# One more table selected on TensorE and one fewer gathered, in a recommendation kernel: embedding rows, pairwise products and a three-layer head

## The chip, the cores and the metric

The kernel runs on one core of one Trainium2 chip. The metric is the device time of one execution in microseconds (us); the time before is the median of three runs. The trace is of one further execution, taken by the hardware profiler; its times count from the start of its span.

Engines in the profile: PE is TensorE's matmul side and PEld its weight loads, DVE is VectorE, ACT is ScalarE, POOL is GpSimd, SP is SyncE, and SPq its queue, which issues DMAs.

## What is computed

Batch 2048, 27 embedding tables of 128 columns. One table has 125000 rows, eight have 12500, twelve have 1250 and six have 1000. For each sample one row of each table is looked up, all 351 pairwise dot products of the 27 rows are formed, 16 dense features are put behind them, and a head of three layers follows.

```python
e = stack([tbl_f[ids[:, f]] for f in range(27)], axis=1)     # 2048 x 27 x 128, float32
z = einsum('bfd,bgd->bfg', e, e)[:, TRIL_I, TRIL_J]          # 351 pairs
h = concatenate([z, dense_ctx], axis=1)                      # 367
h = maximum(h @ W_top1 + b_top1, 0)                          # 512
h = maximum(h @ W_top2 + b_top2, 0)                          # 256
y = h @ W_top3                                               # 2048 x 1
```

## The kernel before, in words

The batch goes through in eight chunks of 256 samples (`CHUNK`), each of two tiles of 128. Features come in two ways.

Gathered features: GpSimd issues one indirect DMA per feature and tile (L314, 128 rows of 512 bytes), 20 for tile 0 and 19 for tile 1 of a chunk, 20 and 20 in the last; 313 in all. TensorE turns (transposes) them four at a time into the PSUM buffer `ps_t` (`turn`, L363), of which there is one, and ScalarE copies them into `feats` (L508). After such a copy ScalarE stages the ids of the same turn of the next chunk (`stage_ids`, L535), on which the gathers of the next chunk wait.

Selected features: the smallest tables stay in SBUF, 125 rows of a block on 125 partitions (8 blocks for 1000 rows, 10 for 1250). Each is split into two parts, `table_hi` (a rounded copy by ScalarE, `make_hi`, L513) and `table_lo` (the rest, by VectorE, L651). VectorE makes one-hot matrices by comparing the ids, which a DMA has spread over all partitions (`ids_rep`, L252), with row numbers (`make_one_hot`, L597), in sets of up to 5 blocks of 256 samples, in a ring of `SET_RING` = 5 buffers. TensorE multiplies: two matmuls per block, hi and lo, into `ps_s` (`select`, L351 and L353), and ScalarE copies the result to `feats` (L508). Seven tables are selected for both tiles. The eighth, `SHARED`, is gathered for tile 0 and selected for tile 1 (width 128); in the last chunk it is gathered for both. A chunk so has 15 sets.

`product` (L379): 8 groups of 32 samples per chunk, 16 matmuls each, into one of two PSUM buffers. ScalarE and VectorE each copy half of a group into `blocks` (two copies each, L508 and L502), and a product waits until the group two before it is copied by both. SP then issues 13 small DMAs that pack `blocks` into `packed` (L262), and `layer1`, `layer2`, `layer3` (L394, L403, L411) run on it a chunk later. Layer1 goes in two halves of 12 matmuls. The PSUM halves that the layers write lie in the banks of `ps_s`, so a layer waits until the last select before it is copied.

Order. Every engine has its own instruction stream, written out by hand: TensorE, ScalarE and VectorE walk the lists `STEPS_0`, `STEPS_1`, `STEPS`, `STEPS_LAST` (L95 to L114). In `STEPS` layer1 of chunk k - 1 stands among the products of chunk k, and layer2 and layer3 of chunk k - 2 after select 6. VectorE makes the first `AHEAD` = 5 sets of the next chunk one by one behind products 1 to 5 (L632) and the rest at the head of the chunk (L627). SP's stream is: the ids, ids spread for chunk 0, the eight raw tables, the weights, then per chunk: wait until all one-hots of chunk k are made, spread the ids of chunk k + 1 (4 pieces of 2 tables), the dense rows, wait for `blocks`, pack. The last chunk is packed by tile, on SP and POOL, and its layers run per tile (`last1` to `last3`).

At the start the raw tables land in memory that is used later: tables 0 and 1 in `gathered[:, 1]`, the others in `blocks`. So the first gathers of tile 1 wait for two `table_lo` (L308).

## Time and profile before

| | before |
|---|---|
| median of 3 runs (lowest, highest) | 439.09 us (437.64, 444.4) |
| time of the profiled execution | 441.61 us |
| its span in the trace | 439.7 us |
| PE busy | 364.0 us, 83% |
| POOL busy | 305.2 us, 69% |
| DVE busy | 239.0 us, 54% |
| ACT busy | 216.5 us, 49% |
| mean granted TensorE clock | 0.965 |
| moved by DMA | 38.10 MB, mean 87 GB/s |

Busy time is the sum of an engine's instructions. Matmuls are pipelined, so the time of one is longer than the step from one to the next; costs below are taken from one start to the next. An engine's idle time is put down to the instruction or DMA that ended it, in brackets behind the row. The granted clock is the share of TensorE's full 2.4 GHz; 0.5 is its other level, 1.2 GHz.

### The profile page before, as it was taken

The numbers are of one execution on the slowest core, as the hardware profiler recorded it, in microseconds if no ns is written. First come the engines' busy times: TensorE is split into PE (matmuls) and PEld (weight loads), VectorE is DVE, ScalarE is ACT, GpSimd is POOL, SyncE is SP. The second block draws the span as 40 slices with busy tenths as digits, with TensorE's granted clock in tenths as the row PEclk, the third lists the DMA queues.
The fourth block names the chain that finished last, engine by engine and source line by source line (L and its number), as shares of the span: only waits on it lengthen the run. The fifth ranks groups of instructions, "written<-read, shape, count | busy, mean of one in ns | idle before, by whom it ended". The sixth has DMA issues, their size and how long they took to land.

```text
span 439.7 us, 7893 instructions
## 1 busy us (share of the span) xinstructions
PE 364.0 (83%) x2829; PEld 349.5 (79%) x2829; DVE 239.0 (54%) x284; ACT 216.5 (49%) x396; POOL 305.2 (69%) x337
## 2 busy tenths in 40 slices
PE   0034407959998999999999999999999969999986
PEld 0034407959988999999999999999899869989986
DVE  1047543269626953696359735973589235934331
ACT  2012225635556654756465636663657336546631
POOL 6757756777777777777777777777777777777220
PEclk9999957969999999999999999999999969999999
DMA  3644552342224237323642283239413551222000
GB/s 78 140 142 142 173 165 72 89 117 66 77 81 121 71 82 104 89 70 78 77 115 66 78 94 104 62 81 85 114 53 83 81 122 54 72 68 55 22 20 1
DMA packets 26080, 38.10 MB, mean 87 GB/s; under 512 B 7611, under 2 KB 19631, under 8 KB 26063
## 3 DMA queue, kind: packets, MB, share of 16 engines
q1 hardware_dynamic: 15727, 17.19, 19.9%
q0 software_dynamic: 10336, 20.68, 17.7%
q8 instruction: 11, 0.18, 0.2%
q14 instruction: 6, 0.05, 0.0%
HBM read 34.85 MB, written 0.01 MB: 79 GB/s over the span
## 4 chain that ended last, share of the span: by engine, by line
PE 44%; POOL 20%; DMA 14%; SPq 8%; issue 8%; DVE 3%; ACT 3%; POOLq 0%; DVEq 0%; ACTq 0%
POOL gathered L314 20%; PE ps_g L379 13%; DMA blocks<-tbl_dram 7%; PE ps_s L351 7%; PE ps_s L353 7%; SPq L267 7%; PE ps_s L394 5%; PE ps_t L363 4%; DMA gathered<-tbl_dram,ids_now 3%; PE ps_s L403 3%; DMA ids_rep<-ids_selected_dram 3%; ACT feats L508 2%; DVE one_hot L597 1%; DVE blocks L502 1%; PE ps_s L444 1%
## 5 line engine op out<-in xcount | busy, mean ns | idle before, releaser
L314 POOL DMA_INDIRECT gathered<-tbl_dram,ids_now x313 | 298.2, 953 | 106.2 <-issue 92.3
L597 DVE TENSOR_TENSOR one_hot<-ids_rep,ps_r 125x1280 fp32r<-125x1280 int32 (+1 forms) x119 | 145.2, 1266 | 40.9 <-DMA ids_rep<-ids_selected_dram 31.5
L351 PE MATMUL ps_s<-one_hot,table_hi 125*128 125x256 f32 (+1 forms) x534 | 136.3, 295 | 36.3 <-DVE one_hot L597 30.7
L351 PEld LDWEIGHTS ps_s<-one_hot,table_hi 125*128 125x128 f32 x534 | 104.9, 196 | 37.4 <-issue 31.8
L353 PE MATMUL ps_s<-one_hot,table_lo 125*128 125x256 f32 (+1 forms) x534 | 131.8, 286 | 0.0
L379 PE MATMUL ps_g<-feats 128*123 128x104 f32 x1024 | 121.2, 275 | 5.6 <-DVE blocks L502 3.4
L379 PEld LDWEIGHTS ps_g<-feats 128*123 128x123 f32 x1024 | 117.8, 193 | 7.5 <-issue 5.6
L502 DVE COPY blocks<-ps_g 27x208 f32<-27x208 f32 x128 | 74.1, 579 | 64.0 <-PE ps_g L379 62.2
L353 PEld LDWEIGHTS ps_s<-one_hot,table_lo 125*128 125x128 f32 x534 | 104.8, 196 | 0.0
L508 ACT ACTIVATE blocks<-ps_g 27x208 f32<-27x208 f32 x128 | 74.7, 584 | 56.8 <-PE ps_g L379 56.0
L508 ACT ACTIVATE feats<-ps_t 128x512 f32<-128x512 f32 x80 | 87.2, 1090 | 28.8 <-PE ps_t L363 27.7
L363 PE MATMUL ps_t<-ident,gathered 128*128 128x128 f32 x313 | 49.8, 282 | 23.9 <-ACT feats L508 19.7
L508 ACT ACTIVATE feats<-ps_s 128x256 f32<-128x256 f32 (+1 forms) x63 | 38.4, 609 | 52.6 <-PE ps_s L353 51.9
L363 PEld LDWEIGHTS ps_t<-ident,gathered 128*128 128x128 f32 x313 | 37.7, 146 | 26.7 <-issue 25.3
L394 PE MATMUL ps_s<-packed,w_sb 128*128 128x256 f32 x168 | 38.8, 379 | 0.7 <-ACT feats L508 0.7
L394 PEld LDWEIGHTS ps_s<-packed,w_sb 128*128 128x128 f32 x168 | 30.8, 190 | 4.6 <-ACT feats L508 0.9
L607 DVE TENSOR_SCALAR h<-ps_s,b_sb 128x256 f32<-128x256 f32 x14 | 6.1, 479 | 46.0 <-PE ps_s L403 46.0
L403 PE MATMUL ps_s<-h,w_sb 128*128 128x256 f32 x112 | 25.9, 385 | 4.1 <-ACT feats L508 4.1
L403 PEld LDWEIGHTS ps_s<-h,w_sb 128*128 128x128 f32 x112 | 20.7, 190 | 7.9 <-ACT feats L508 5.4
L508 ACT ACTIVATE table_hi<-blocks 125x1024 fp32r<-125x1024 f32 (+1 forms) x6 | 6.8, 1128 | 26.0 <-DMA blocks<-tbl_dram 26.0
L545 ACT ACTIVATE h<-ps_s,b_sb 128x256 f32<-128x256 f32 x28 | 11.7, 470 | 15.1 <-PE ps_s L394 15.1
L535 ACT ACTIVATE ids_now<-ids_all 128x4 int32 (+1 forms) x80 | 16.3, 215 | 1.0 <-DMA ids_all<-ids_gathered_dram 1.0
(32 smaller groups left out, 62.5 us busy)
## 6 DMA issues: line engine op xcount, KB each, us to landing
ids_rep<-ids_selected_dram SPq DMA_DIRECT2D x32, 256.0 KB, 10.2
gathered<-tbl_dram,ids_now POOLq DMA_INDIRECT x313
blocks<-tbl_dram SPq DMA_DIRECT2D x4, 500.0 KB
blocks<-tbl_dram SPq DMA_DIRECT2D x2, 625.0 KB
gathered<-tbl_dram SPq DMA_DIRECT2D x2, 500.0 KB
w_sb<-w_dram SPq DMA_DIRECT2D x2, 256.0 KB
w_sb<-w_dram SPq DMA_DIRECT2D x1, 512.0 KB
packed<-blocks SPq DMA_DIRECT2D x7, 52.0 KB
```

Of the source, the lines that this page charges most:

```text
L267: sp.dma_start(raw_table(i), tables[f].rearrange("(p b) d -> p (b d)", p=RP)).then_inc(raw_loaded[i], 16)
L314: pool.indirect_dma_start(gathered[:, j, s, :], None, tables[GATHERED[s]], bass.IndirectOffsetOnAxis(ids_now[:, j, s:s + 1], 0),).then_inc ...
L351: pe.matmul(ps_s[:, i % 2, 0:width], table_hi[:, rows, :], picks, start=(first + b == 0), stop=False)
L353: mm = pe.matmul(ps_s[:, i % 2, 0:width], table_lo[:, rows, :], picks, start=False, stop=(first + b == BLOCKS[i] - 1))
L363: mm = pe.transpose(ps_t[:, s, :], gathered[:, j, first + s, :], ident[:])
L379: mm = pe.matmul(out, four.rearrange("p s f -> p (s f)")[:, 0:MS], four[:, :, 0:NF - 1], start=True, stop=True)
L394: mm = pe.matmul(ps_m[n], w1_sb[0:kk, c, out * P:(out + 1) * P], packed[0:kk, c, :], start=(c == 0), stop=(c == KC - 1))
L403: mm = pe.matmul(ps_m[n], w2_sb[:, c, n * P:(n + 1) * P], h1[:, c, :], start=(c == 0), stop=(c == N1 - 1))
L502: last = copy(dst, src)
L508: return act.activation(dst, src, ACT.Copy)
L535: act.activation(ids_now[:, j, first:first + n], ids_all[:, bass.ds((k * TILES + j) * NG + first, n)], ACT.Copy).then_inc(ids_staged, 1)
L597: dve.tensor_tensor(one_hot[:, at % SET_RING, 0:n * width].rearrange("p (b s) -> p b s", b=n), ids_rep[0:RP, i, CHUNK - width:].unsqueeze( ...
```

## The change

Nine tables are selected for both tiles (six of 8 blocks, three of 10: 78 blocks in place of 68) and 18 features gathered in every tile, 288 gathers in all. No table is shared between the two ways. A chunk has 18 sets of one-hots, the ring holds 3, and VectorE makes 3 ahead.

The raw tables get their own place, and `table_lo` is written over them. Each is loaded by two DMAs, of rows 0 to 111 and 112 to 124. The gathers of tile 1 no longer wait at the start.

The ids are spread in three pieces of three tables. Each has a semaphore, and SP issues each as soon as the one-hots of its three tables are made for the chunk before.

All three layers of chunk k - 1 stand in chunk k: both halves of layer1 between turns of tile 1 and selects 7 and 8, layer2 and layer3 among products 0 to 3. Chunk 1 has the same steps as the others. Select 7 and 8 wait for the relus of the half of layer1 before them; select 0 waits for `y_made`.

```diff
 NF = 27
 ROWS = [125000, 12500, 1250, 1250, 12500, 12500, 12500, 1250, 1250, 12500, 1250, 1250, 1250, 12500,
         1000, 12500, 1250, 12500, 1000, 1250, 1000, 1250, 1000, 1000, 1250, 1250, 1000]
-N_SELECTED = 8
+N_SELECTED = 9
 SELECTED = sorted(range(NF), key=lambda f: ROWS[f])[:N_SELECTED]
...
 BLOCKS = [ROWS[f] // RP for f in SELECTED]
 BLOCK_AT = [sum(BLOCKS[:i]) for i in range(N_SELECTED)]
-WIDTH = [CHUNK] * (N_SELECTED - 1) + [TILE]
-SELECTED_SLOT = [NG + i for i in range(N_SELECTED - 1)] + [NG - 1]
 SET = 5
-SETS = [(i, b, min(SET * CHUNK // WIDTH[i], n - b)) for i, n in enumerate(BLOCKS)
-        for b in range(0, n, SET * CHUNK // WIDTH[i])]
+SETS = [(i, b, min(SET, n - b)) for i, n in enumerate(BLOCKS) for b in range(0, n, SET)]
 NS = len(SETS)
-SETS_SHARED = sum(i == N_SELECTED - 1 for i, _, _ in SETS)
-SET_RING = 5
+SET_RING = 3
 AHEAD = SET_RING
-IDS_PIECE = 2
+IDS_PIECE = 3
 RAW_AHEAD = 4
-RAW_IN_GATHERED = 2
+RP_PARTS = [(0, 112), (112, RP)]
 SLOT = 32
...
 PRODUCTS_1 = [("product", 4), ("product", 5), ("product", 6), ("product", 7)]
-STEPS_0 = [("select", 0), ("select", 1), ("select", 2), ("turn0", 0), ("select", 3), ("turn0", 1), ("turn0", 2),
-           ("select", 4), ("turn0", 3), ("select", 5), ("turn0", 4), ("select", 6), ("turn1", 0), ("product", 0),
-           ("product", 1), ("select", 7), ("turn1", 1), ("product", 2), ("turn1", 2), ("product", 3), ("turn1", 3),
-           ("turn1", 4)] + PRODUCTS_1
-STEPS_1 = [("select", 0), ("select", 1), ("turn0", 0), ("select", 2), ("turn0", 1), ("select", 3), ("turn0", 2),
-           ("select", 4), ("turn0", 3), ("select", 5), ("select", 6), ("layer1", 0), ("turn0", 4), ("select", 7),
-           ("turn1", 0), ("product", 0), ("product", 1), ("turn1", 1), ("product", 2), ("turn1", 2), ("product", 3),
-           ("turn1", 3), ("layer1", 1), ("turn1", 4)] + PRODUCTS_1
+STEPS_0 = [("select", 0), ("select", 1), ("select", 2), ("turn0", 0), ("select", 3), ("turn0", 1), ("select", 4),
+           ("turn0", 2), ("select", 5), ("turn0", 3), ("select", 6), ("turn0", 4), ("turn1", 0), ("select", 7),
+           ("turn1", 1), ("select", 8), ("turn1", 2), ("product", 0), ("product", 1), ("turn1", 3), ("product", 2),
+           ("product", 3), ("turn1", 4)] + PRODUCTS_1
 STEPS = [("select", 0), ("select", 1), ("turn0", 0), ("select", 2), ("turn0", 1), ("select", 3), ("turn0", 2),
-         ("select", 4), ("turn0", 3), ("select", 5), ("turn0", 4), ("select", 6), ("layer2", 2), ("turn1", 0),
-         ("product", 0), ("layer3", 2), ("product", 1), ("select", 7), ("turn1", 1), ("product", 2), ("turn1", 2),
-         ("layer1", 0), ("turn1", 3), ("product", 3), ("turn1", 4), ("layer1", 1)] + PRODUCTS_1
+         ("select", 4), ("turn0", 3), ("select", 5), ("turn0", 4), ("select", 6), ("turn1", 0), ("layer1", 0),
+         ("turn1", 1), ("select", 7), ("turn1", 2), ("layer1", 1), ("turn1", 3), ("select", 8), ("turn1", 4),
+         ("product", 0), ("layer2", 0), ("product", 1), ("product", 2), ("layer3", 0), ("product", 3)] + PRODUCTS_1
 STEPS_LAST = [("select", 0), ("select", 1), ("turn0", 0), ("select", 2), ("turn0", 1), ("select", 3), ("turn0", 2),
-              ("select", 4), ("turn0", 3), ("select", 5), ("turn0", 4), ("select", 6), ("layer2", 2), ("product", 0),
-              ("layer3", 2), ("turn1", 0), ("product", 1), ("turn1", 1), ("product", 2), ("turn1", 2),
-              ("layer1", 0), ("turn1", 3), ("product", 3), ("turn1", 4), ("layer1", 1)] + PRODUCTS_1 + [
-              ("last1", 0), ("layer2", 1), ("layer3", 1), ("last2", 0), ("last3", 0), ("last1", 1), ("last2", 1),
-              ("last3", 1)]
+              ("select", 4), ("turn0", 3), ("select", 5), ("turn0", 4), ("select", 6), ("turn1", 0), ("layer1", 0),
+              ("turn1", 1), ("select", 7), ("turn1", 2), ("layer1", 1), ("select", 8), ("turn1", 3),
+              ("product", 0), ("layer2", 0), ("product", 1), ("product", 2), ("layer3", 0), ("product", 3),
+              ("turn1", 4)] + PRODUCTS_1 + [
+              ("last1", 0), ("last2", 0), ("last3", 0), ("last1", 1), ("last2", 1), ("last3", 1)]
 assert NT <= 5 and NS % SET_RING == 0 and all(ROWS[f] % RP == 0 for f in SELECTED)
 assert N_SELECTED % IDS_PIECE == 0
-assert (NG - 1) % 4 > 0 and N1 + N2 <= N_SELECTED and N1 == 4
+assert N1 + N2 <= N_SELECTED and N1 == 4
...
+        raw_at = nc.sbuf_base
+        table_raw = sb("table_raw", [RP, sum(BLOCKS), DIM])
+        table_lo = nc.alloc_sbuf_tensor_at("table_lo", [RP, sum(BLOCKS), DIM], F32R, offset=raw_at)
         row_id = sb("row_id", [RP, sum(BLOCKS)])
...
-            place, first = (gathered[:, 1], 0) if i < RAW_IN_GATHERED else (blocks[:], RAW_IN_GATHERED)
-            at = (BLOCK_AT[i] - BLOCK_AT[first]) * DIM
-            return place.rearrange("p a b -> p (a b)")[0:RP, at:at + BLOCKS[i] * DIM]
+            return table_raw[:, BLOCK_AT[i]:BLOCK_AT[i] + BLOCKS[i], :].rearrange("p b d -> p (b d)")
         def at_least(eng, semaphore, value):
...
         def _(sp):
             def load_ids_rep(k):
-                for i in range(0, N_SELECTED, IDS_PIECE):
+                for q in range(N_SELECTED // IDS_PIECE):
+                    i = q * IDS_PIECE
+                    if not is_first(k):
+                        sp.wait_ge(one_hot_made, NS * (k - 1) + sets_through(i + IDS_PIECE - 1))
                     src = ids_selected[i:i + IDS_PIECE, bass.ds(k * CHUNK, CHUNK)]
                     sp.dma_start(ids_rep[:, i:i + IDS_PIECE, :], src.partition_broadcast(P)
-                                 ).then_inc(ids_rep_loaded, 16)
+                                 ).then_inc(ids_rep_loaded[q], 16)
             def pack(k):
...
-                sp.dma_start(raw_table(i), tables[f].rearrange("(p b) d -> p (b d)", p=RP)).then_inc(raw_loaded[i], 16)
+                for p0, p1 in RP_PARTS:
+                    sp.dma_start(raw_table(i)[p0:p1, :], tables[f].rearrange("(p b) d -> p (b d)", p=RP)[p0:p1, :]
+                                 ).then_inc(raw_loaded[i], 16)
             for c in range(KC):
...
             sp.dma_start(b2_sb[:], b2).then_inc(weights_loaded, 16)
-            sp.wait_ge(one_hot_made, NS)
             load_ids_rep(1)
             pack(0)
             with sp.Fori(1, CHUNKS - 1) as k:
-                sp.wait_ge(one_hot_made, NS * (k + 1))
                 load_ids_rep(k + 1)
...
-                    if is_first(k) and j == 1:
-                        pool.wait_ge(lo_made, RAW_IN_GATHERED)
-                    for i, (first, n) in enumerate(turns(k, j)):
+                    for i, (first, n) in enumerate(TURNS):
...
         def _(pe):
-            def select(k, i):
+            def select(k, i, halves):
                 if i == 0:
                     at_least(pe, selected_copied, N_SELECTED * k)
+                    at_least(pe, y_made, k)
                 elif i >= 2:
                     pe.wait_ge(selected_copied, N_SELECTED * k + i - 1)
-                if i == 0 and not (isinstance(k, int) and k < 2):
-                    pe.wait_ge(h1_made, N1 * (k - 1))
-                if i == 7 and isinstance(k, int) and k == 1:
-                    pe.wait_ge(h1_made, N1 // 2)
-                if isinstance(k, int):
+                if halves > 0:
+                    pe.wait_ge(h1_made, N1 * (k - 1) + N1 // 2 * halves)
+                if is_first(k):
...
@@ -368,7 +355,7 @@
                 if q == 0:
                     pe.wait_ge(turned_copied, TILES * NT * k + NT * (j + 1))
-                    pe.wait_ge(selected_copied, N_SELECTED * (k + 1) - (j == 0 or is_last(k)))
+                    pe.wait_ge(selected_copied, N_SELECTED * (k + 1))
                 n = GROUPS * j + q
                 at_least(pe, blocks_by_act, TILES * GROUPS * k + n - 1)
...
                 i, first, n = SETS[at]
-                width = WIDTH[i]
-                if at == 0:
-                    dve.wait_ge(ids_rep_loaded, 16 * (N_SELECTED // IDS_PIECE) * (k + 1))
+                if first == 0 and i % IDS_PIECE == 0:
+                    dve.wait_ge(ids_rep_loaded[i // IDS_PIECE], 16 * (k + 1))
                 at_least(dve, one_hot_used, NS * k + at - SET_RING + 1)
                 rows = slice(BLOCK_AT[i] + first, BLOCK_AT[i] + first + n)
                 dve.tensor_tensor(
-                    one_hot[:, at % SET_RING, 0:n * width].rearrange("p (b s) -> p b s", b=n),
-                    ids_rep[0:RP, i, CHUNK - width:].unsqueeze(1).broadcast_to([RP, n, width]),
-                    ps_r[0:RP, rows].unsqueeze(2).broadcast_to([RP, n, width]), ALU.is_equal,
+                    one_hot[:, at % SET_RING, 0:n * CHUNK].rearrange("p (b s) -> p b s", b=n),
+                    ids_rep[0:RP, i, :].unsqueeze(1).broadcast_to([RP, n, CHUNK]),
+                    ps_r[0:RP, rows].unsqueeze(2).broadcast_to([RP, n, CHUNK]), ALU.is_equal,
                 ).then_inc(one_hot_made, 1)
...
             def turn_of_loop(k, more):
                 if not is_first(k):
-                    for at in range(AHEAD, NS - (SETS_SHARED if is_last(k) else 0)):
+                    for at in range(AHEAD, NS):
                         make_one_hot(k, at)
                 for kind, i in steps(k):
```

## Rows read from the trace of the kernel before

**Rows 1.** Chain of waits: its time by line, one piece (start, us, what).
```profile
by line: POOL gathered L314 19.6%; PE ps_g L379 13.2%; issue 7.7%; DMA blocks<-tbl_dram 7.3%; PE ps_s L351 7.2%; PE ps_s L353 7.2%; SPq L267 7.0%; PE ps_s L394 5.4%; PE ps_t L363 4.4%; DMA gathered<-tbl_dram,ids_now 3.4%; PE ps_s L403 3.3%;
...
134.99 2.61 PE ps_s L394 x12
```

**Rows 2.** Stages: length, busy PE, PEld, DVE, ACT, POOL, clock, DMA share, GB/s.
```profile
69.00:103.28 34.28, 29.04 (x230) 28.27 (x229) 17.83 (x21) 18.02 (x34) 25.92 (x28) 0.87 0.31 85
...
235.69:280.39 44.70, 43.87 (x355) 42.37 (x353) 28.64 (x35) 25.72 (x48) 33.96 (x36) 1.00 0.45 85
...
325.94:376.50 50.56, 46.21 (x355) 44.56 (x353) 28.80 (x35) 25.96 (x48) 38.37 (x41) 0.93 0.36 82
...
419.28:439.70 20.42, 15.36 (x114) 14.04 (x112) 3.81 (x11) 3.54 (x10) 2.73 (x5) 1.00 0.04 10
```

**Rows 3.** Timeline, POOL: start, us, line, operation, count, [idle before <-what ended it].
```profile
4.25 1.17 POOL L314 DMA_INDIRECT gathered<-tbl_dram,ids_now  x1 [2.04 <-ACT ids_now L535]
...
33.76 0.94 POOL L314 DMA_INDIRECT gathered<-tbl_dram,ids_now  x1 [4.53 <-DVE table_lo L651]
...
308.14 0.94 POOL L314 DMA_INDIRECT gathered<-tbl_dram,ids_now  x1 [0.30 <-issue]
...
356.86 0.95 POOL L314 DMA_INDIRECT gathered<-tbl_dram,ids_now  x1 [0.30 <-issue]
```

**Rows 4.** Timeline, SP and PE in the chunk at 325.94.
```profile
329.81 8.69 SPq L262 DMA_DIRECT2D packed<-blocks  x11
...
340.05 2.09 SPq L252 DMA_DIRECT2D ids_rep<-ids_selected_dram  x4
...
356.87 1.11 PE L363 MATMUL ps_t<-ident,gathered 128*128 128x128 f32 x4 [3.54 <-DMA gathered<-tbl_dram,ids_now]
```

**Rows 5.** Stages (columns as in rows 2): table loads, and ids spread over gathers.
```profile
44.70:47.30 2.60, 2.19 (x11) 1.79 (x9) 0.53 (x1) 1.07 (x2) 1.99 (x3) 1.00 0.81 226
341.00:355.00 14.00, 11.64 (x89) 10.83 (x87) 3.52 (x7) 4.55 (x8) 10.65 (x12) 0.99 0.55 85
```

**Rows 6.** Timeline, ACT and DVE at the start: hi of two tables, one-hots.
```profile
24.64 1.06 ACT L508 ACTIVATE table_hi<-gathered 125x1024 fp32r<-125x1024 f32 x1 [20.50 <-DMA gathered<-tbl_dram]
...
26.96 2.34 DVE L597 TENSOR_TENSOR one_hot<-ids_rep,ps_r 125x1280 fp32r<-125x1280 int32 x2
...
66.13 1.27 ACT L508 ACTIVATE table_hi<-blocks 125x1280 fp32r<-125x1280 f32 x1 [4.35 <-DMA blocks<-tbl_dram]
```

**Rows 7.** Timeline, PE in the chunk at 235.69: first rows of its steps.
```profile
246.50 0.60 PE L363 MATMUL ps_t<-ident,gathered 128*128 128x128 f32 x4
...
248.82 0.60 PE L363 MATMUL ps_t<-ident,gathered 128*128 128x128 f32 x4
249.17 0.36 PE L351 MATMUL ps_s<-one_hot,table_hi 125*128 125x256 f32 x1
...
252.44 3.72 PE L403 MATMUL ps_s<-h,w_sb 128*128 128x256 f32 x16 [0.69 <-ACT feats L508]
...
256.44 1.86 PE L379 MATMUL ps_g<-feats 128*123 128x104 f32 x16
258.14 0.97 PE L411 MATMUL ps_s<-w_sb,h 128*128 128x1 f32 x8
258.97 1.94 PE L379 MATMUL ps_g<-feats 128*123 128x104 f32 x16
```

**Rows 8.** Timeline, ACT and PE in chunk 1: relus, then select 7.
```profile
122.52 0.84 ACT L545 ACTIVATE h<-ps_s,b_sb 128x256 f32<-128x256 f32 x2 [3.01 <-PE ps_s L394]
...
123.46 0.30 PE L351 MATMUL ps_s<-one_hot,table_hi 125*128 125x128 f32 x1 [0.60 <-issue]
```

**Rows 9.** Timeline, DVE: one-hots at a chunk's head, copies and one-hots between products.
```profile
237.71 11.93 DVE L597 TENSOR_TENSOR one_hot<-ids_rep,ps_r 125x768 fp32r<-125x768 int32 x10
...
277.37 1.16 DVE L502 COPY blocks<-ps_g 27x208 f32<-27x208 f32 x2
278.56 1.49 DVE L597 TENSOR_TENSOR one_hot<-ids_rep,ps_r 125x1280 fp32r<-125x1280 int32 x1
```

More of the change, by code:

```diff
@@ L78, in is_last, with sets_through @@
     return isinstance(k, int) and k == CHUNKS - 1
[L81 to L85 removed]
+TURNS = [(s, min(4, NG - s)) for s in range(0, NG, 4)]
+def sets_through(i):
+    return sum(t <= i for t, _, _ in SETS)
 PRODUCTS_1 = [("product", 4), ("product", 5), ("product", 6), ("product", 7)]
[L95 to L98 removed]
@@ L469, in turn_of_loop @@
                         layer1(k - 1, i, selects)
+                        halves += 1
                     if kind == "layer2":
-                        layer2(k - i, k, selects)
+                        layer2(k - 1, k, selects)
                     if kind == "layer3":
-                        layer3(k - i)
+                        layer3(k - 1)
                     if kind == "last1":
@@ L533, in stage_ids @@
             def stage_ids(k, j, i):
[L534 removed]
+                first, n = TURNS[i]
                 act.activation(ids_now[:, j, first:first + n],
```

53 lines of the change are left out of this document (20 added, 33 removed).

## Prediction

> **What bounds the kernel now.** I read the page's chain of waits, then a table by stage, then PE's and DVE's timelines. The chain [rows 1] is shared: gathers on POOL, selects, products and table loads. The stages [rows 2] say why. PE starts its selects of chunk 1 at 103.28 us, the chunk at 235.69 takes 44.70 us with PE busy 43.87, the one at 325.94 takes 50.56, the tail behind the last 20.42. POOL issues 39 gathers in 356.86 - 308.14 = 48.72 us [rows 3], 1.25 each: slower than PE, but it began at 4.25, far ahead, so PE catches up only in the chunk at 325.94. There ids go out at 340.05, and PE gets the rows that it waits for only at 356.87 [rows 4]: while the ids are spread (1 MB, about 15 us, at 85 GB/s [rows 5]) gathers hardly land. So the kernel is bound first by a start of 103 us in which tables arrive one by one, then by PE, at two places by gathers.
>
> **The start.** `make_hi` begins at 24.64 for table 0 and at 66.13 for the eighth [rows 6], 5.9 us apart: DMA sets the start. After: ids are 9/8 as long, +1.7 us. Tables come in rows 0:112 and 112:125. I take for table 0 some 5 us in place of about 9 (0.5 MB with ten waiting gathers, 0.66 MB, at the 226 GB/s seen at 44.70 [rows 5]), so `make_hi(0)` at 23 (bounds 21 and 26). For the others: at 226 GB/s, of which gathers take 52 (64 KB each 1.25 us), a table of 0.5 MB needs 3 us, at the present pace 5.9; I take 3, as the stretch at 44.70 shows the rate with both kinds of load in flight, and keep 5.9 as a rival. Then DVE is next: hi 1.17 and lo 1.15 lie between 24.64 and 26.96, two one-hots take 2.34 [rows 6]; so 3.5 us a table of 8 blocks, 1.4 + 2.8 = 4.2 for each of three tables of 10. From 23: + 1.2 for hi, + 6 x 3.5 + 3 x 4.2 = 57.8, PE's last set + 1.2, copy + 0.8: products begin at 59.8. They take 8 x 1.7, two turns 0.7, and 1.4 of waits on DVE (below): chunk 1 would begin at X = 75.5; ids of chunk 1, queued behind the weights, may add 3. I take 77.
> The Trainium skill ("DMA: Bandwidth & Descriptors", section on why a DMA increments its semaphore by 16) says a load from SP runs on the largest k up to 16 that divides its outermost count: 5 for 125 rows, 16 for 112, 13 for 13. By that rule the tables are clear of the path; the same page's rules for kernel authors say of two transfers to disjoint partition halves "Don't bother". By that one a ninth table would come at 73 (a rival, below).
> X can't help fully. In chunk 1 POOL is late: 36 gathers of chunk 0 end near 51 (45 us of issue, 4.25, and 2 of margin), and turn1 3 of chunk 1 needs 34 more, issued by 93. ids of chunk 2 go out behind the packed runs, whose issue ends at 329.81 + 8.69 = 338.5, 12.6 into the chunk at 325.94 [rows 4], so at X + 12.7 = 89.7, and block for 15 x 9/8 = 17 us: the rows land near X + 30.5, PE wants them at X + 26.5. That costs 4, and a later X costs as much less: X with this stall is 81, bounds 79 and 85 (the stall of 3.54 in [rows 4] came with a granted clock of 0.93 over its stage in [rows 2], so with some 7 us at 1.2 GHz in place of 2.4; that is the upper bound).
>
> **A chunk on PE after.** From [rows 7]: a table of 8 blocks with its turn 248.82 - 246.50 = 2.32 (turn 0.35); a table of 10 has 20 matmuls for 16 in 1.97, so 2.43; layer2 with a turn 256.44 - 252.44 = 4.0, so layer2 3.56; product 1.70; layer3 0.83; a half of layer1 2.61 [rows 1]. Sum: select 0 and 1 3.86; 0.35; four of 2.32; 0.35; select 6 2.43; then 3 turns 1.25, 2 halves 5.2, select 7 2.43; turn 0.4, select 8 2.43, short turn 0.25; products 13.64, layer2 3.56, layer3 0.83: 46.0. Before it was 44.7 less 0.84 and 0.3 of waits, 43.5: the ninth table whole (+2.43), the eighth at full width (+0.16), 3 or 4 transposes fewer (-0.3).
> The waits are new. (1) PE enters a layer only when the last select is copied: 0.84 us from select 6's end (249.17 + 2.43) to 252.44 [rows 7]. Now a turn (0.44) lies between, so 0.4, twice; before product 0 with a turn of two, 0.5. (2) select 7 and 8 need both relus of the half before: ACT's two took 122.52 to 123.36 and PE began select 7 at 123.46 [rows 8], 0.8 after its turn. In `STEPS` before, no select waited so, as half 0 had a turn, a product and a turn behind it, and half 1 all of product 4 to 7. Now twice: 1.6. (3) DVE: one-hots 0 to 2 follow products 1 to 3, which now stand together. A copy takes 1.2 and a one-hot 0.95 or 1.49 (a pair 2.39) [rows 9] against PE's 1.70, and PE may be two products ahead. Product 1 ends at 6.97 after product 0's start; DVE: copy to 8.4, one-hot to 9.9, copy 2 to 11.1, one-hot and finish to 12.1, copy 3 to 13.3, one-hot to 14.75, copy 4 to 16.0, copy 5 to 17.1. PE would start product 5 at 12.9 (needs copy 3: 13.4) and 6 at 15.1 (needs copy 4: 16.0): 1.4 in all. (4) A pair of one-hots costs DVE 11.93 / 5 = 2.39 [rows 9], PE's table 2.32; with a ring of 3, not 5, DVE is late once by 0.2. Queued behind it are the products' copies, 10 us later. Waits: 0.8 + 0.5 + 1.6 + 1.4 + 0.2 = 4.5. A chunk: 50.5, between 48 (half of them hidden) and 52.
> POOL's 36 gathers take 45.2: no bound any more, and each chunk it gains 5 us on PE, so the stall of chunk 1 doesn't return.
>
> **Edits that cost nothing.** lo in place: the same DVE pass. The wait for lo in front of gathers of tile 1, gone: 4.53 us of POOL [rows 3] that PE's slower chunk 1 hides. The second DMA of each table: SP is far ahead of the data; without that cover 1 to 2 us. Three waits in ids: SP has packed until 12.6 of a chunk, when sets 0 to 11 are made; the third piece waits until 23, nothing but the dense load stands behind it, and it is wanted at 64. Packed runs end issue at 12.6 and layer1 now wants them at 16.7, not 30: 2 us of margin if they land in 2. y_made in front of select 0: long passed.
>
> **Tail.** The last chunk: 50.5 less 1.4 (no one-hots) plus 0.8 (turn1 4 right ahead of product 4) is 49.9. Behind its products PE lacks layer2 and 3 of chunk 6 (3.56, 0.83, a relu 1.0), but the packed pieces of the second tile set last1(1): I take 1.8 off 20.4, bounds 0 and 5: 18.6.
>
> **Sum.** 81 + 6 x 50.5 + 49.9 + 18.6 = 452.5 us of span, 12.8 over 439.7. That execution took 441.61, the median is 439.09, 2.5 less: 452 on the median's scale would be 439.09 + 12.8; I say 451.
>
> **Rivals.**
> (A) Faster. PE waits only for work, since turns and copies cover (1) to (4): a chunk is 46.0, above POOL's 45.2, and the sum 81 + 7 x 46 + 18.6 = 422. For it: ACT is idle half the time. Against: [rows 8], where the relus were bare. It decides below 47.3 a chunk. 0.1.
> (B) DVE keeps up: 1.6 a chunk and the turn waits half hidden, 48.5: 439, the same. 0.2.
> (C) The split doesn't speed the loads (the "don't bother" of above, here as the queue staying at one table in 5 to 7 us): `make_hi(8)` at 73, X = 97, no gather stall: 97 + 303 + 49.9 + 18.6 = 468. Against: 226 GB/s at 44.70 [rows 5]. 0.1.
> (D) Packed runs land after 16.7, or gathers starve again: 1.5 us a chunk, 461. 0.1.
> (E) My forecast, 0.5: 443 to 458 by itself, of which 0.12 lies within 2%.
> Slower is then 0.38 + 0.1 + 0.1 = 0.58, the same 0.2 + 0.12 = 0.32, faster 0.1 (2% is 8.8 us, about what this kernel's runs can tell from none). The range takes in B, D and E: 438 to 461.
>
> **What would show it.** Chunk 1 on PE at 75 to 80; `make_hi` of tables 1 to 8 waiting for no DMA; a stall on gathers near 103 and none later; a later chunk of 50.5 with 0.8 in front of select 7 and 8 and DVE ahead of products 5 and 6; POOL waiting for staged ids by chunk 7. I am wrong if a chunk takes under 48, or if PE waits for packed in front of layer1.

## The result and the profile after

| | before | after |
|---|---|---|
| median (runs, lowest to highest) | 439.34 us (4, 437.64 to 444.4) | 452.06 us (4, 451.34 to 454.44) |
| ratio, 95% interval | | 1.0312, [1.0253, 1.0371] |
| profiled execution, its span | 441.61, 439.7 us | 451.35, 449.2 us |
| PE starts chunk 1 | 103.28 us | 79.13 us |
| one later chunk on PE | 44.70 us | 50.54 us (six: 79.13 to 382.36) |
| behind the last product | 20.42 us | 15.72 us |

The kernel became 3.1% slower. Ratios here and below are those of the mean times of the executions in the fast state, each to the kernel before as it was timed again beside that run (medians 439.18 to 441.41 us in the experiments). No interval in this document holds 1; wholly beyond 2% are only those of the change and of run 4.

Seven chunks on PE took 439.7 - 103.28 - 20.42 = 316.0 us of the span before and 449.2 - 79.13 - 15.72 = 354.35 after: 38.3 us lost, against 24.2 won at the start and 4.7 in the tail. PE is now busy 86% of the span, and POOL's work fell (288 gathers for 313).

From the page of the kernel after: busy time by engine, GB/s moved in 40 equal slices of the span, and the chain of waits by engine.

```profile
PE 384.5 (86%) x2984; PEld 363.8 (81%) x2984; DVE 273.5 (61%) x310; ACT 215.2 (48%) x406; POOL 285.0 (63%) x313
...
GB/s 72 145 253 243 200 124 69 83 76 142 54 62 80 118 91 53 81 77 140 53 64 70 125 81 53 53 79 137 52 52 67 128 80 53 41 6 1 1 28 8
...
PE 69%; DVE 8%; issue 6%; ACT 6%; SPq 5%; DMA 5%; DVEq 0%
```

POOL's gathers were the longest link before [rows 1]; POOL no longer stands in the chain. The tables arrive in the third to fifth slice at 200 to 253 GB/s.

Stages of the kernel after: the start, chunks 1 and 6, the last chunk, the tail, then a stretch in which ids go out and the one behind it (columns as in [rows 2]).

```profile
0.00:79.13 79.13, 42.28 (x320) 40.64 (x321) 46.60 (x46) 34.40 (x63) 59.73 (x71) 0.98 0.71 157
79.13:129.73 50.60, 47.57 (x371) 44.73 (x370) 32.50 (x37) 25.22 (x49) 38.40 (x41) 1.00 0.52 85
...
331.81:382.36 50.55, 47.30 (x372) 44.74 (x370) 32.46 (x37) 25.21 (x49) 34.05 (x37) 1.00 0.37 78
382.36:433.48 51.12, 47.04 (x372) 44.48 (x370) 29.25 (x34) 25.91 (x39) 3.41 (x6) 1.00 0.07 15
433.48:449.20 15.72, 11.13 (x90) 10.31 (x88) 2.76 (x8) 3.53 (x10) 2.73 (x5) 1.00 0.07 13
...
92.00:102.00 10.00, 8.98 (x65) 8.18 (x65) 6.45 (x6) 4.49 (x10) 7.55 (x9) 1.00 0.92 77
102.00:108.00 6.00, 5.40 (x33) 4.27 (x32) 0.73 (x1) 3.32 (x7) 4.48 (x6) 1.00 0.97 147
```

Chunks 1 to 6 are alike to 0.1 us, with the full clock. In a chunk of 50.5 PE is busy 47.3; before it was busy 43.87 of 44.70 [rows 2].

PE in chunk 2, timeline: six of its waits, in brackets what ended each.

```profile
146.55 2.83 PE L381 MATMUL ps_s<-packed,w_sb 128*128 128x256 f32 x12 [0.45 <-ACT feats L495]
...
150.38 0.38 PE L338 MATMUL ps_s<-one_hot,table_hi 125*128 125x256 f32 x1 [0.57 <-ACT h L532]
...
153.70 2.86 PE L381 MATMUL ps_s<-packed,w_sb 128*128 128x256 f32 x12 [0.26 <-ACT feats L495]
...
157.57 0.38 PE L338 MATMUL ps_s<-one_hot,table_hi 125*128 125x256 f32 x1 [0.56 <-ACT h L532]
...
160.98 1.94 PE L366 MATMUL ps_g<-feats 128*123 128x104 f32 x16 [0.65 <-ACT feats L495]
...
176.82 3.66 PE L366 MATMUL ps_g<-feats 128*123 128x104 f32 x32 [0.65 <-DVE blocks L489]
```

These are the waits that the prediction named: layer1's two halves for the copy of the select before, select 7 and 8 for the relus, product 0 for the last copies, and a late product for VectorE's copy. The last comes from this queue on VectorE, from its timeline in the same chunk:

```profile
169.39 1.49 DVE L580 TENSOR_TENSOR one_hot<-ids_rep,ps_r 125x1280 fp32r<-125x1280 int32 x1
170.91 1.04 DVE L489 COPY blocks<-ps_g 27x208 f32<-27x208 f32 x2
171.99 0.95 DVE L580 TENSOR_TENSOR one_hot<-ids_rep,ps_r 125x768 fp32r<-125x768 int32 x1
173.04 1.04 DVE L489 COPY blocks<-ps_g 27x208 f32<-27x208 f32 x2
174.12 1.49 DVE L580 TENSOR_TENSOR one_hot<-ids_rep,ps_r 125x1280 fp32r<-125x1280 int32 x1
```

A copy, a one-hot, and again, without a gap: 2.1 to 2.6 us a group against PE's 1.7. The prediction had VectorE late for products 5 and 6; here PE waits once, ahead of product 6. How much of a chunk each of the two causes costs can't be read from idle time alone, so the first two experiments take each away by itself.

### The profile page after: what moved, and what is told of

Read it like the earlier page. It is cut to its first block, busy times and chain, and to the rows that moved or that the text cites. A ratio compares the mean times of both kernels' runs of the same rounds, so it can differ in the third digit from the quotient of the medians.

```text
span 449.2 us, 8403 instructions
## 1 busy us (share of the span) xinstructions
PE 384.5 (86%) x2984; PEld 363.8 (81%) x2984; DVE 273.5 (61%) x310; ACT 215.2 (48%) x406; POOL 285.0 (63%) x313
## 4 chain that ended last, share of the span: by engine, by line
PE 69%; DVE 8%; issue 6%; ACT 6%; SPq 5%; DMA 5%; DVEq 0%
PE ps_g L366 18%; PE ps_s L338 16%; PE ps_s L340 15%; PE ps_s L381 9%; PE ps_s L390 5%; DMA table_raw<-tbl_dram 5%; DVE blocks L489 4%; SPq L259 4%; PE ps_t L350 4%; ACT feats L495 3%; DVE one_hot L580 3%; ACT h L532 1%; PE ps_s L398 1%; SPq L282 1%; DVE table_lo L634 1%
## 5 line engine op out<-in xcount | busy, mean ns | idle before, releaser
L303 POOL DMA_INDIRECT gathered<-tbl_dram,ids_now x288 | 277.9, 965 | 102.7 <-issue 83.5
L580 DVE TENSOR_TENSOR one_hot<-ids_rep,ps_r 125x1280 fp32r<-125x1280 int32 (+1 forms) x144 | 179.6, 1302 | 28.7 <-PE ps_s L340 27.9
L338 PE MATMUL ps_s<-one_hot,table_hi 125*128 125x256 f32 x624 | 158.7, 293 | 37.1 <-DVE one_hot L580 28.2
L338 PEld LDWEIGHTS ps_s<-one_hot,table_hi 125*128 125x128 f32 x624 | 120.1, 192 | 41.1 <-issue 38.6
L340 PE MATMUL ps_s<-one_hot,table_lo 125*128 125x256 f32 x624 | 152.8, 283 | 0.0
L366 PE MATMUL ps_g<-feats 128*123 128x104 f32 x1024 | 117.6, 272 | 12.3 <-ACT feats L495 7.5
L340 PEld LDWEIGHTS ps_s<-one_hot,table_lo 125*128 125x128 f32 x624 | 120.2, 193 | 0.0
L495 ACT ACTIVATE feats<-ps_t 128x512 f32<-128x512 f32 (+1 forms) x80 | 82.3, 1029 | 1.2 <-PE ps_t L350 1.1
L495 ACT ACTIVATE feats<-ps_s 128x256 f32<-128x256 f32 x72 | 45.4, 631 | 74.6 <-PE ps_s L340 74.6
L634 DVE TENSOR_TENSOR table_lo<-table_raw,table_hi 125x1024 fp32r<-125x1024 f32 (+1 forms) x9 | 11.7, 1303 | 21.8 <-ACT table_hi L495 21.8
L495 ACT ACTIVATE table_hi<-table_raw 125x1024 fp32r<-125x1024 f32 (+1 forms) x9 | 10.2, 1131 | 30.0 <-DMA table_raw<-tbl_dram 30.0
```

The costliest lines, as they stand in the source:

```text
L303: pool.indirect_dma_start(gathered[:, j, s, :], None, tables[GATHERED[s]], bass.IndirectOffsetOnAxis(ids_now[:, j, s:s + 1], 0),).then_inc ...
L338: pe.matmul(ps_s[:, i % 2, 0:CHUNK], table_hi[:, rows, :], picks, start=(first + b == 0), stop=False)
L340: mm = pe.matmul(ps_s[:, i % 2, 0:CHUNK], table_lo[:, rows, :], picks, start=False, stop=(first + b == BLOCKS[i] - 1))
L366: mm = pe.matmul(out, four.rearrange("p s f -> p (s f)")[:, 0:MS], four[:, :, 0:NF - 1], start=True, stop=True)
L495: return act.activation(dst, src, ACT.Copy)
L580: dve.tensor_tensor(one_hot[:, at % SET_RING, 0:n * CHUNK].rearrange("p (b s) -> p b s", b=n), ids_rep[0:RP, i, :].unsqueeze(1).broadcast_ ...
```

## The experiments

**1. Layer1 behind the last select (layers).** Both halves of layer1 are moved behind select 8, so that no select waits for relus and the relus have products and turns over them.

```diff
-  ..., ("turn1", 0), ("layer1", 0), ("turn1", 1), ("select", 7), ("turn1", 2), ("layer1", 1), ("turn1", 3),
-  ("select", 8), ("turn1", 4), ("product", 0), ("layer2", 0), ("product", 1), ("product", 2), ("layer3", 0), ...
+  ..., ("turn1", 0), ("select", 7), ("turn1", 1), ("select", 8), ("turn1", 2), ("layer1", 0), ("turn1", 3),
+  ("product", 0), ("layer1", 1), ("turn1", 4), ("product", 1), ("layer2", 0), ("product", 2), ("layer3", 0), ...
+STEPS_LAST = STEPS + [("last1", 0), ...]
```

> Both halves of layer1 come behind select 8 (one turn between), so no select waits for relus and three waits for copies of selects become one. The theory (the waits of chunk 1 to 7 stand where the profile of the changed kernel has them: 0.45 + 0.57 + 0.26 + 0.56 + 0.65 us around the layers and product 0) gives 0.4 for them, and 0.6 in place of 1.2 us for products behind VectorE: a chunk of 47.4 in place of 50.5 us, in all about 430 us. The rival (the waits only move, as ScalarE and VectorE have then relus and copies at once among the products) gives a chunk of 49.5 or more and 445 us or more.

Measured: 435.04 us, ratio to the kernel before 0.987, [0.9794, 0.9946]. Chunks 1 and 3 as stages:

```profile
77.56:131.67 54.11, 48.29 (x372) 46.30 (x370) 32.60 (x37) 25.77 (x49) 41.01 (x44) 0.94 0.50 83
...
178.81:225.94 47.13, 46.11 (x371) 44.61 (x370) 32.66 (x37) 25.62 (x49) 35.71 (x38) 1.00 0.53 86
```

A chunk fell from 50.54 to 47.13, so the place of layer1 costs 3.41 us a chunk, more than the waits in front of it on PE's timeline show (0.45 + 0.57 + 0.26 + 0.56 + 0.65 = 2.49, of which one of 0.44 stays in this run). Chunk 1 took 7 us more than chunk 3: there PE waited 5.27 us for gathered rows at 104.28 with the ids going out from 90.17, a stall that the changed kernel itself does not have. PE's busy time is 2.2 us higher in it at a granted clock of 0.94. The chunk met its expectation (47.4); the total lies 5 us above the expected 430, which had no such chunk 1.

**2. One-hots ahead of the products (onehots).** VectorE makes the three sets for the next chunk ahead of product 0 and behind its copy, not behind products 1 to 3.

```diff
+                if more:
+                    make_one_hot(k + 1, 0)
...
-                        if more and 0 <= i - 1 < AHEAD:
-                            make_one_hot(k + 1, i - 1)
+                        if more and i == 0:
+                            make_one_hot(k + 1, 1)
+                            make_one_hot(k + 1, 2)
```

> The steps of the changed kernel, but VectorE makes one-hot 0 of the next chunk ahead of product 0 and one-hots 1 and 2 right behind its copy, under layer2, in place of behind products 1 to 3. The theory (products 5 and 6 wait for VectorE, 1.2 us a chunk) gives a chunk of 49.3 and 443 to 445 us in all; none of the other waits changes. The rival (the products wait for ScalarE's copies or for PSUM anyway) gives 451 to 453.

Measured: 447.33 us, ratio 1.0142, [1.0062, 1.0222]. A chunk, stages:

```profile
178.99:228.43 49.44, 46.94 (x372) 44.66 (x370) 33.00 (x37) 25.85 (x49) 37.36 (x40) 1.00 0.41 85
```

The wait for VectorE's copy is gone, the other five stand as they were, and a chunk is 1.10 us shorter. In chunk 1 PE waits 0.51 us for gathers, which the changed kernel did not. The trace had shown 0.65 of idle time; the prediction had 1.4, the expectation 1.2. In all it came 2 to 4 us above the expected 443 to 445.

**3. Both edits (both).**

> Both of the above. If the waits are independent and PE's work is 46.0 us a chunk, a chunk takes 46.5 us and the whole 421 us: 4% below the kernel before. If PE's work was read too low, or POOL (45.2 us a chunk) takes over, a chunk is above 47.5 and the whole above 428.

Measured: 430.27 us, ratio 0.9751, [0.9675, 0.9828]. A chunk, stages:

```profile
177.74:224.10 46.36, 45.90 (x372) 44.54 (x370) 33.10 (x37) 26.08 (x49) 34.96 (x38) 1.00 0.44 86
```

PE's timeline: the wait on gathers in chunk 1, and the one wait that is left in chunk 2.

```profile
110.04 0.65 PE L345 MATMUL ps_t<-ident,gathered 128*128 128x128 f32 x4 [2.32 <-DMA gathered<-tbl_dram,ids_now]
...
153.77 2.83 PE L376 MATMUL ps_s<-packed,w_sb 128*128 128x256 f32 x12 [0.44 <-ACT feats L490]
```

A chunk takes 46.36, 4.18 less than in the changed kernel (the parts: 3.41 and 1.10, so the second is worth 0.77 once the first is made). This run keeps the ninth table and all else of the change and is faster than the kernel before, so what made the change slower was the order of steps. A chunk is still 1.66 longer than before the change; the gain comes from the start. The total missed its expectation by 9 us. Six of them are in view: PE began chunk 1 at 82.52, not 79.1 (3.4), and chunk 1 took 2.5 more than a later one. From 72 to 80 us the granted clock was 0.84 and then 0.74, behind waits of 0.99 and 1.69; run 2 had the same two waits (1.01, 1.69) there at the full clock, so why the clock fell stays open.

**4. One DMA per table (one_dma).** The changed kernel with `RP_PARTS = [(0, RP)]`.

> The changed kernel with one DMA of 125 rows per table again. If the split is what made the loads fast (rows of 112 spread over 16 DMA engines, 125 over 5), the tables come 5 to 7 us apart, the ninth hi part at 72 to 75 us, PE begins chunk 1 at 95 to 98 in place of 79.1, later chunks take the same 50.5, and the whole is 468 us. If the loads became fast because the raw tables have a place of their own or since less else is in flight, it stays at 452.

Measured: 473.8 us, ratio 1.0731, [1.0643, 1.082]. The start as a stage:

```profile
0.00:101.88 101.88, 46.78 (x321) 44.80 (x321) 47.31 (x46) 34.40 (x63) 68.77 (x81) 0.93 0.57 128
```

ScalarE's ninth hi part, timeline:

```profile
70.98 1.27 ACT L495 ACTIVATE table_hi<-table_raw 125x1280 fp32r<-125x1280 f32 x1 [3.08 <-DMA table_raw<-tbl_dram]
```

The first and the ninth of the kernel after:

```profile
23.25 1.06 ACT L495 ACTIVATE table_hi<-table_raw 125x1024 fp32r<-125x1024 f32 x1 [19.21 <-DMA table_raw<-tbl_dram]
...
48.33 1.29 ACT L495 ACTIVATE table_hi<-table_raw 125x1280 fp32r<-125x1280 f32 x1
```

With one DMA a hi part follows each 5.4 us (27.51 for the first, 70.98 for the ninth), with two each 3.1 (23.25 to 48.33), and the ninth no longer waits for its table. The split is worth 22.8 us at the start of chunk 1 and 21.7 in all. Chunk 1 began some 4 us later than expected, as products of chunk 0 did not begin before 85.69.

While tables come, with one DMA (one_dma, 30 to 44 us), then with two (kernel after, 24 to 36 us), stages:

```profile
30.00:44.00 14.00, 7.50 (x32) 6.98 (x32) 9.13 (x8) 2.56 (x3) 10.95 (x11) 1.00 0.44 153
...
24.00:36.00 12.00, 7.95 (x41) 7.78 (x42) 11.59 (x11) 4.35 (x6) 9.56 (x9) 1.00 1.05 254
```

The DMA engines (last column but one) were busy 0.44 of the time with one DMA a table and throughout with two (1.05 as this view counts). The packets of SP's queue took 27.6% of 16 engines with one and 76.8% with two. The Trainium skill ("DMA: Bandwidth & Descriptors", section on why a DMA increments its semaphore by 16) would have 125 rows on 5 DMA engines and 112 on 16; 27.6% is a little under 5 of 16, so the trace agrees. The same page's rules for kernel authors say of two transfers to disjoint partition halves "Don't bother"; for 125 rows cut into 112 and 13 the measurement decides otherwise, 452.06 against 473.8 us.

**5. The split in the kernel before (before_split).** Two DMAs per table, nothing else.

```diff
-                sp.dma_start(raw_table(i), tables[f].rearrange("(p b) d -> p (b d)", p=RP)).then_inc(raw_loaded[i], 16)
+                for p0, p1 in [(0, 112), (112, RP)]:
+                    sp.dma_start(raw_table(i)[p0:p1, :], tables[f].rearrange("(p b) d -> p (b d)", p=RP)[p0:p1, :]
+                                 ).then_inc(raw_loaded[i], 16)
...
-                act.wait_ge(raw_loaded[i], 16)
+                act.wait_ge(raw_loaded[i], 32)
```

> The kernel before with one edit: each raw table loaded by two DMAs, rows 0 to 111 and 112 to 124. If the start is bound by these loads, PE begins chunk 1 near 80 us in place of 103. The theory (POOL with 39 gathers of 1.25 us a chunk sets the end of the kernel before, whatever the start) lets through only what POOL itself gains, some 4.5 us of its wait for the lo parts and 2 to 3 of its wait for staged ids: 431 to 434 us, with long waits of PE on gathers in later chunks. The rival (the start is on the path as it stands in the chain of waits) gives 439 - 23 = 416.

Measured: 437.45 us, ratio 0.9925, [0.9891, 0.9959]. The start as a stage:

```profile
0.00:82.95 82.95, 45.09 (x304) 43.00 (x304) 42.59 (x43) 33.38 (x61) 62.77 (x72) 0.90 0.69 141
```

The chain of waits by line, from its page; then, from the timelines, one of PE's stalls on gathers in a late chunk, and POOL's last gather:

```profile
POOL gathered L316 54%; DMA gathered<-tbl_dram,ids_now 6%; PE ps_g L381 5%; PE ps_s L396 2%; PE ps_t L365 2%; PE ps_s L405 2%; PE ps_s L353 2%; PE ps_s L355 2%; PE ps_s L446 1%; PE ps_g L433 1%; PE ps_t L433 1%; DMA ids_all<-ids_gathered_dram 1%; PE ps_s L413 0%; DVE blocks L504 0%; ACT feats L510 0%
...
352.25 1.11 PE L365 MATMUL ps_t<-ident,gathered 128*128 128x128 f32 x4 [3.87 <-DMA gathered<-tbl_dram,ids_now]
...
401.11 0.94 POOL L316 DMA_INDIRECT gathered<-tbl_dram,ids_now  x1 [0.31 <-issue]
```

PE began chunk 1 20.3 us earlier and the kernel ended 3.3 us earlier. POOL's gathers are 54% of the chain, where they were 19.6% [rows 1], and PE's waits on gathers rose from 4.2 us in 2 places to 19.2 in 8: POOL issues 39 gathers a chunk in 48.72 us [rows 3] wherever PE stands. The mechanism is the expected one; the time lies above the expected 431 to 434, as POOL gained less than it was given. Its last gather came at 401.11 for 405.64, 4.5 us earlier, though its waits for lo parts and for staged ids were gone: its 313 gathers took 302.7 us for 298.2. An earlier start is worth little here unless gathers are also taken away; the change does both.

**6. Fewer ids to spread, in the kernel before (before_ids16).** For chunks 1 to 7 the ids go to 16 partitions, not 128; seven eighths of the spreading are left out, and the selected rows of these chunks are then wrong.

```diff
-                    sp.dma_start(ids_rep[:, i:i + IDS_PIECE, :], src.partition_broadcast(P)
+                    n = P if is_first(k) else 16
+                    sp.dma_start(ids_rep[0:n, i:i + IDS_PIECE, :], src.partition_broadcast(n)
```

> The kernel before, but the ids of chunks 1 to 7 are spread to 16 partitions in place of 128, an eighth of the bytes (left out: the selected rows of these chunks are not the right ones; every instruction of the engines stays). The theory (gathers hardly land while ids are spread) says that rows land 2 to 3 us behind their issue in every chunk, PE's waits for gathers (0.65 and 3.54 us, with the slow clock behind the second) nearly vanish as does VectorE's wait of 3 us a chunk for ids: about 434 us, bounded by POOL. The rival (the gathers are late because POOL issues them late) leaves the two waits and the time, 438 to 441.

Measured: 442.18 us, ratio 1.004, [1.0002, 1.0077]. Of the two waits for gathers in the kernel before, the one ahead of 310.64 is gone and the one of 3.54 in chunk 6 became 0.80; in the last chunk, which had none, there are now three, of 2.17, 1.49 and 2.75. Together they are 7.2 us, where they were 4.2. The first and the last of them on PE's timeline, with POOL's last gather:

```profile
380.86 0.66 PE L364 MATMUL ps_t<-ident,gathered 128*128 128x128 f32 x4 [2.17 <-DMA gathered<-tbl_dram,ids_now]
...
402.62 0.95 POOL L315 DMA_INDIRECT gathered<-tbl_dram,ids_now  x1 [0.31 <-issue]
...
405.28 0.66 PE L364 MATMUL ps_t<-ident,gathered 128*128 128x128 f32 x4 [2.75 <-DMA gathered<-tbl_dram,ids_now]
```

The expected gain of some 5 us did not come. Most of the stall of [rows 4] did come from the ids, but behind it stood POOL's pace: the last wait ends 2.66 us after POOL issued its very last gather. PE, freed of one wait, ran into the next.

**7. All ids held back (late_ids).** On top of 3: SP waits for all one-hots of chunk k before it spreads any ids of chunk k + 1.

```diff
-                        sp.wait_ge(one_hot_made, NS * (k - 1) + sets_through(i + IDS_PIECE - 1))
+                        sp.wait_ge(one_hot_made, NS * k)
```

> The version with both changes of order (layers behind select 8, one-hots under the layers), but SP spreads all three pieces of ids once all one-hots of the chunk are made, some 23 us into it, in place of at 12.7. In chunk 1 of that version PE waited 2.3 us for gathers issued while the first two pieces were being spread. If that is the cause, these gathers are now issued and landed ahead of the ids, chunk 1 takes 46.5 to 47 us in place of 48.9 and the whole 427 to 428 us. If the gathers are late in chunk 1 because POOL is, the wait stays; if the ids come too late for one-hot 0 of the next chunk, every chunk becomes longer than 46.4.

Measured: 431.55 us, ratio 0.9814, [0.975, 0.9877]. Chunk 1 as a stage:

```profile
88.04:134.38 46.34, 45.90 (x372) 44.54 (x370) 32.76 (x37) 25.71 (x49) 35.07 (x38) 1.00 0.33 87
```

VectorE and PE in chunk 0, timeline:

```profile
68.39 1.49 DVE L575 TENSOR_TENSOR one_hot<-ids_rep,ps_r 125x1280 fp32r<-125x1280 int32 x1 [8.70 <-DMA ids_rep<-ids_selected_dram]
...
71.08 6.51 PE L361 MATMUL ps_g<-feats 128*123 128x104 f32 x32 [5.01 <-DVE blocks L484]
```

The expectation held for chunk 1 (46.5 to 47 said, no gather stall), not for the whole (427 to 428 said): the ids of chunk 1 came 8.7 us late for VectorE, whose copies stand behind the one-hot, and PE waited 5.01 for those. From 72 to 76 us the granted clock was then 0.50. The stall moved into chunk 0.

**8. Late ids and earlier turns in chunk 0 (best).** 7, and in `STEPS_0` turn1 3 stands behind product 0 and turn1 4 behind product 1.

> The same, and in chunk 0 the last two turns of tile 1 stand behind products 0 and 1, so that product 4 no longer waits 1.7 us for ScalarE's copy of the last turn. The theory gives 1.7 us less than the version without it, 425 to 427 us, 3% below the kernel before; the rival (chunk 0 waits for something else at the same place, VectorE's copies or its ids) gives no change.

Measured: 428.74 us in 6 runs, ratio 0.9746, [0.9687, 0.9804]. PE began chunk 1 at 85.03, 3.0 us earlier than in 7, and it took 46.32; the wait for ScalarE is gone, and one of 4.30 for VectorE's copies behind the late ids stands there. The median is 2.8 below that of 7, where 1.7 was said. By the median this is the fastest kernel of the study, but its interval and those of 3 and 10 overlap, so none of the three is shown to be the fastest.

**9. Only the ids of chunk 1 early (best_two).**

The edit against 8:

```diff
-                        sp.wait_ge(one_hot_made, NS * k)
+                        early = isinstance(k, int) and k == 1
+                        sp.wait_ge(one_hot_made, sets_through(i + IDS_PIECE - 1) if early else NS * k)
```

> Both changes of order and the two turns of chunk 0 placed behind products 0 and 1, as in the version before; but SP spreads the ids of chunk 1 piece by piece as in the changed kernel, and holds back only those of chunks 2 to 7 until all one-hots are made. Holding back all of them made chunk 0 wait 4 to 5 us for VectorE and its ids, and took the wait for gathers out of chunk 1. If these two are separate, PE begins chunk 1 at 79 to 80 us, every later chunk takes 46.35, and the last chunk and the tail 64.7 as with both changes: 79.5 + 6 x 46.35 + 64.7 = 422.3 us of span, 424 us as a time, 3.5 to 4% below the kernel before. If POOL (45.2 us a chunk) lies close behind PE, a wait for gathers comes back in a middle chunk and the time stays at 427 or more.

Measured: 431.56 us, ratio 0.9789, [0.9734, 0.9845]. Chunk 1 as a stage:

```profile
77.64:135.36 57.72, 48.39 (x371) 46.68 (x370) 33.03 (x37) 26.06 (x49) 43.70 (x47) 0.91 0.44 81
```

Its stall on PE's timeline:

```profile
111.69 1.11 PE L346 MATMUL ps_t<-ident,gathered 128*128 128x128 f32 x4 [8.89 <-DMA gathered<-tbl_dram,ids_now]
```

PE began chunk 1 at 77.64, 7.4 us ahead of 8, and finished it 4 us behind it (135.36 against 131.35). All three pieces of ids went out together at 97.76; POOL went on with a gather each 1.25 us, and the rows that PE wanted at 102.80 landed at 111.69. That this was the ids and not POOL's pace is what the next run tests.

**10. Ids behind the gathers of the chunk (ids_behind_gathers).** On top of 3, with the turns of 8: SP waits until the last gathers of chunk k have landed before it spreads the ids of chunk k + 1.

```diff
+                sp.wait_ge(rows_gathered[1][NT - 1], 16 * TURNS[-1][1] * (k + 1))
                 load_ids_rep(k + 1)
```

> Both changes of order and the two turns of chunk 0 behind products 0 and 1; SP issues the pieces of ids of a chunk when their one-hots are made, as in the changed kernel, but for chunks 2 to 7 only once the last gathers of the chunk before have landed. In the version before, PE began chunk 1 at 77.6 us and lost 8.9 in it for gathers that were issued while ids were being spread. If it is this meeting that costs, and not POOL's pace, chunk 1 now has gathers by about 101 us, takes 46.4, PE begins chunk 2 at 124 and the whole is 124 + 5 x 46.35 + 63.2 = 419 us of span, 421 as a time: 4.4% below the kernel before. If POOL's pace is what costs, a wait for gathers of several us stays in chunk 1 or comes in chunk 2, and the time stays at 427 or more.

Measured: 429.28 us, ratio 0.9761, [0.9721, 0.9801]. Chunks 1 and 2 as stages:

```profile
77.72:128.77 51.05, 48.00 (x372) 46.08 (x370) 32.49 (x37) 25.47 (x49) 38.55 (x42) 0.97 0.49 84
128.77:175.06 46.29, 45.85 (x372) 44.48 (x370) 32.90 (x37) 25.91 (x49) 35.02 (x38) 1.00 0.48 87
```

VectorE's wait for ids in chunk 1, timeline:

```profile
110.66 1.49 DVE L576 TENSOR_TENSOR one_hot<-ids_rep,ps_r 125x1280 fp32r<-125x1280 int32 x1 [12.97 <-DMA ids_rep<-ids_selected_dram]
```

The gather stall of 8.89 us is gone with nothing but the ids moved, so it came from the ids. The ids are late in its stead: they go out at 102.33, VectorE waits for them, and PE waits 2.32 for VectorE's relu behind that one-hot. The expected 421 did not come, chunk 1 taking 51.05 and not 46.4. Chunk 1 ends at 131.4, 134.4, 131.35, 135.4 and 128.8 us in runs 3, 7, 8, 9 and 10, though it starts anywhere from 77.6 to 88.0. In these runs an early start of chunk 1 is mostly given back; how to pass ids and gathers by each other without a loss stays open.

## Why the prediction was right, and where it was not

Said: 451 us on the median's scale, 452.5 of span, slower at 0.58. Measured: 452.06, and 449.2 of span; the sum was 3.3 us above the span. The median stands 2.9 above the profiled span, where the working had taken it 0.6 below, so the two numbers on the median's scale meet by more than the sum deserves. The 3.3 are made of errors in both directions: 1.9 too much for the start of chunk 1, 2.9 for the tail, 1.2 too little for the last chunk and 0.2 for the six before it. Point by point:

- **A chunk.** 46.0 of work and 4.5 of waits, 50.5; measured 50.54. Run 3 bears out the division: 46.36 with one wait of 0.44 left, so 45.9 of work, and 4.18 for the two causes. The terms of work as listed add up to 46.26, not 46.0, with a turn of 0.35 listed once more than `STEPS` has it; without it they give 45.9. Within the waits sizes were off. (1) and (2), the layers' waits, were put at 0.8 + 0.5 + 1.6 = 2.9; moving layer1 won 3.41, and 0.44 still stayed (runs 1 and 3). The idle time in front of select 7 and 8 is 0.57 and 0.56, not 0.8; that of layer1 0.45 and 0.26 (said 0.4), of product 0 0.65 (said 0.5). (3), VectorE behind products 1 to 3, put at 1.4, cost 1.1 (run 2). The errors have opposite signs, so that the total of a chunk meets the measured one to 0.04 is partly luck. (4), 0.2 for the ring, was not tested by itself.
- **The step that failed: the gather stall in chunk 1.** "block for 15 x 9/8 = 17 us" puts the rows 17.8 us behind the moment at which the ids go out (X + 12.7 to X + 30.5), 4 behind the moment at which PE wants them. PE did not wait for a gather in any chunk. SP and PE in chunk 1 of the kernel after, then PE in chunk 1 of run 2, timelines:

```profile
91.75 11.51 SPq L243 DMA_DIRECT2D ids_rep<-ids_selected_dram  x3
...
106.03 0.65 PE L350 MATMUL ps_t<-ident,gathered 128*128 128x128 f32 x4
...
107.52 0.65 PE L350 MATMUL ps_t<-ident,gathered 128*128 128x128 f32 x4 [0.51 <-DMA gathered<-tbl_dram,ids_now]
```

The times at which ids go out and PE wants the rows were right: 91.75, where X + 12.7 is 91.83, and 106.03, 14.3 us later. The rows were there by then. The four runs that did wait show when rows land: 14.1 us after the ids went out in run 1 (90.17, a wait of 5.27, for the turn before), 14.7 in run 2 (92.81, a wait of 0.51), 14.9 in run 3 (95.15, a wait of 2.32) and 13.9 in run 9 (97.76, a wait of 8.89). So the mechanism is real, and what failed is its size: the ids hold the rows back for 14 to 15 us, not 17.8, and PE comes 14.3 behind them, so that a stall of 4 became none, or one of 0.5 in run 2. By the prediction's own words a later X costs as much less, so with X at 79.13 in place of 77 it left a stall of 1.9, and none came. The term was high from its start, as the 15 us that it scales up stand for 1 MB at 85 GB/s, which is 12.3. Two pieces of the ids went out at 91.75 (0.79 MB, 10.2 us at 77 GB/s) and the third only at about 103, when its one-hots were made, with 147 GB/s from 102 to 108 against 77 before; but run 9 had all three out at once and the same 14 us, so the pause between the pieces is not shown to be what let the rows through.
- **The start.** `make_hi(0)` was put at 23 and came at 23.25; the split was worth about what was said (run 4: 21.7 us in all; rival C had 468, and run 4, which makes that rival true, took 473.8). But products of chunk 0 began at 62.95, not 59.8. The prediction had VectorE set the pace of the tables and named as a sign that tables 1 to 8 wait for no DMA; seven of these eight did, 0.46 to 2.36 us each. ScalarE's copy of a turn came late among the hi parts: PE waited 4.37 us for it, and VectorE 3.10 for PE. The products of chunk 0 did not wait for VectorE, against the 1.4 put for it, but 1.55 for ScalarE's copy ahead of product 4. Without the stall X, the start of chunk 1, was put at 77, and 79.13 was measured: 2.1 too early, and 1.9 too late with the stall of 4. Two errors of opposite sign; that the one left in the sum is small is partly luck.

Kernel after, at the start, PE's timeline:

```profile
43.87 1.09 PE L350 MATMUL ps_t<-ident,gathered 128*128 128x128 f32 x4 [4.37 <-ACT feats L495]
```

- **POOL.** That 36 gathers a chunk leave it no bound was right: it waited for staged ids already while PE was in chunks 4 and 5; the prediction had it do so by chunk 7. Kernel after, POOL's timeline:

```profile
237.19 0.95 POOL L303 DMA_INDIRECT gathered<-tbl_dram,ids_now  x1 [2.48 <-ACT ids_now L522]
...
287.81 0.94 POOL L303 DMA_INDIRECT gathered<-tbl_dram,ids_now  x1 [5.98 <-ACT ids_now L522]
```

- **The last chunk and the tail.** 49.9 was put and 51.12 came: turn1 4 right ahead of product 4 costs 1.69, not 0.8, and select 8 waits 0.97. The tail was 15.72, not 18.6: the gain was put at 1.8 and was 4.7. Last1 of tile 1 waited for the packed pieces only in its last eight matmuls, 0.55 us; the prediction had named that wait and given it most of the saved layers back.

Kernel after, PE in the last chunk and behind it, timeline:

```profile
409.91 0.36 PE L338 MATMUL ps_s<-one_hot,table_hi 125*128 125x256 f32 x1 [0.97 <-issue]
...
426.51 3.69 PE L366 MATMUL ps_g<-feats 128*123 128x104 f32 x32 [1.69 <-ACT feats L495]
...
442.70 1.16 PE L418 MATMUL ps_g<-packed_last,w_sb 124*128 124x128 f32 x8 [0.55 <-DMA packed_last<-blocks]
```

- **The rivals.** A (waits covered, 46 a chunk) was false for this order and true for another: run 3 has 46.36. Its total of 422 did not come even then (430.27, span 427.9), since chunk 1 gives back part of the start (run 3). B fell with 50.54 against 48.5, C with the hi parts, and D too: layer1 waited for ScalarE's copies, not for packed runs.
